# First attention stage of a four-stage kernel: order of loads and first scores, one transposition of the encoder rows, own scores on VectorE, order of the row weights

### What does this kernel compute?

```python
d = encoder_hc.shape[-1]
w1, w2, w3 = (w_sim[:d], w_sim[d:2 * d], w_sim[2 * d:])
Sim = (encoder_hc @ w1)[:, :, None] + (decoder_hq @ w2)[:, None, :] + jnp.einsum('bid,bjd->bij', encoder_hc * w3, decoder_hq) + b_sim[0]
A = jax.nn.softmax(Sim, axis=2)
hq_hat = jnp.einsum('bij,bjd->bid', A, decoder_hq)
Batt = jax.nn.softmax(jnp.max(Sim, axis=2), axis=1)
hc_bar = jnp.einsum('bi,bid->bd', Batt, encoder_hc)[:, None, :]
hc_hat = jnp.broadcast_to(hc_bar, encoder_hc.shape)
feats = jnp.concatenate([encoder_hc, hq_hat, encoder_hc * hq_hat, encoder_hc * hc_hat], axis=-1)
hcq = feats @ W_qv + b_qv
...
x = x + _L0_xattn_ref(_layernorm(x, axis=-1), ctx_1024, L0_xattn_w_sim, L0_xattn_b_sim, L0_xattn_W_qv, L0_xattn_b_qv)
```

### What does the change do?

The loads are issued in the order in which the first batch wants them (first 512 rows of x, the head of the constants, ctx of batch 0 in halves, then the rest of x), `raw` has two buffers, and the statistics are made for the first batch and then for the other three. The scores of the first batch's four tiles go to `sc`, `av`, `ex` and `sc`; six matmuls into `tp` stand ahead of them. The encoder rows are transposed once, and ScalarE keeps a copy in one of three `enc_t`. Own scores become a VectorE multiply and sum along the row, with `w1` spread to all partitions (a new input `w_row`). The steps of the row weights stand between parts of the values, and the projection is cut into pieces with waits of their own. The loop is written out for each batch. The diff is cut to its core; lines taken out are those of the functions printed above.

```diff
--- before.py
+++ after.py
...
+def stats_chain(nc, m, dve, stat, sqrt_done, cols=slice(0, T), steps=0, roots=1):
+
+    mean_e, m2_e, mean_o, m2_o = (m.bn[:, cols, k] for k in (1, 2, 4, 5))
...
-        raw = sb("raw", [P, KD * M])
+        raw = [sb(f"raw{q}", [P, KD * M]) for q in range(2)]
-        enc_t = sb("enc_t", [P, KD, S])
+        enc_t = [sb(f"enc_t{q}", [P, KD, S]) for q in range(3)]
...
+        wrow = sb("wrow", [P, D])
+        own = sb("own", [P, T])
-        av = [ps(f"av{q}", [P, S]) for q in range(2)]
+        av = ps("av", [P, KD * S])
...
+        def bank(b, t):
+
+            return (sc, av, ex, sc)[t] if b == 0 else sc
...
             @block.sync
             def _(sp):
+                def load(n):
...
+                    for half in range(2):
+                        if n >= 2:
+                            sp.wait_ge(s["raw_lo"], 2 * (n - 2) + half + 1)
+                        if n % 2 == 0:
+                            sp.dma_start(raw_of(n, half), dram["ctx_t"][half * P:(half + 1) * P, b * M:(b + 1) * M]
+                                         ).then_inc(s[f"raw_in0{half}"], 16)
...
+                sp.dma_start(m.x[:, FIRST, :], dram["x"][0:S, :].rearrange("(t p) d -> p t d", p=P)).then_inc(s["x_in0"], 16)
+                sp.dma_start(m.const[:, 0:C_THR], dram["const"][:, 0:C_THR]).then_inc(s["head_in"], 16)
+                sp.dma_start(wsim[:], dram["w_sim"]).then_inc(s["wsim_in"], 16)
+                load(0)
+                sp.dma_start(m.x[:, REST, :], dram["x"][S:B * S, :].rearrange("(t p) d -> p t d", p=P)).then_inc(s["x_in1"], 16)
+                load(1)
+                sp.dma_start(m.const[:, C_THR:C_END], dram["const"][:, C_THR:C_END]).then_inc(s["const_in"], 16)
+                sp.dma_start(bsim[:], dram["b_sim"].partition_broadcast(P)).then_inc(s["w_in"], 16)
+                sp.dma_start(wrow[:], dram["w_row"].partition_broadcast(P)).then_inc(s["w_in"], 16)
+                sp.dma_start(bqv[:], dram["b_qv"].partition_broadcast(P)).then_inc(s["w_in"], 16)
+                load(2)
+                sp.dma_start(wqv[:], dram["W_qv"].rearrange("(c p) d -> p c d", p=P)).then_inc(s["w_in"], 16)
+                load(3)
+                sp.wait_ge(s["zero_ready"], 1)
+                for k in range(2):
+                    sp.dma_start(dram["ybuf"][k * ROWS:k * ROWS + T * P, :].rearrange("(t p) d -> p t d", p=P),
+                                 zero[:].unsqueeze(1).broadcast_to([P, T, D])).then_inc(s["ybuf_zero"], 16)
+                for n in range(4, 2 * B):
+                    load(n)
                 sp.wait_ge(s["ybuf_zero"], 32)
...
-                    pe.wait_ge(s["exp_done"], b * TB + t + 1)
+                    if b or t == LAST:
+                        pe.wait_ge(s["exp_done"], b * TB + t if b else 1)
+                    elif t == 2:
+                        pe.wait_ge(s["enc_t_ready"], KD)
...
+                    of_hq = [(hq_t, [wqv[:, KD + k, :] for k in range(KD)])] * KD
+                    of_enc = [(enc_t[b % 3], [wenc[:, k, :] for k in range(KD)])] * KD
+                    of_prod = [(prod_t, [wqv[:, 2 * KD + k, :] for k in range(KD)])] * KD
+
+                    pe.wait_ge(s["w_in"], 64)
+                    pe.wait_ge(s["hc_ready"], b + 1)
+                    pe.wait_ge(s["hq_a"], b + 1)
+                    pe.wait_ge(s["hq_d"], b + 1)
+                    piece(0, True, False, of_hq)
                     pe.wait_ge(s["wenc_ready"], b + 1)
+                    piece(0, False, False, of_enc)
+                    piece(2, True, False, of_hq + of_enc)
                     pe.wait_ge(s["prod_ready"], b + 1)
+                    piece(0, False, True, of_prod)
+                    piece(1, True, True, of_hq + of_enc + of_prod).then_inc(s["proj_done"], 1)
+                    piece(2, False, True, of_prod)
+                    piece(3, True, True, of_hq + of_enc + of_prod).then_inc(s["proj_done"], 1)
+
...
+                def turn_maximum(p):
+
+                    pe.wait_ge(s["mrow_ready"], p + 1)
+                    if p < B - 1:
+                        pe.wait_ge(s["enc_t_ready"], (p + 2) * KD)
+                    if p:
+                        pe.wait_ge(s["x_ready"], p * 2)
+                    nc.tensor.transpose(ex[0:1, 8:8 + P], mrow[:], ident).then_inc(s["mrow_tp"], 1)
+
+                def spread_maximum(p):
+                    pe.wait_ge(s["const_in"], 16)
+                    pe.wait_ge(s["ngmax1_ready"], p + 1)
+                    nc.tensor.matmul(ex[:, 136:137], m.const[0:1, C_ONES:C_ONES + P], ngmax1[:],
+                                     start=True, stop=True).then_inc(s["ngmax_bc"], 1)
...
+                pe.wait_ge(s["head_in"], 16)
+                pe.wait_ge(s["enc_ready"], TB)
+                turn_enc(0)
+                pe.wait_ge(s["raw_hi"], 1)
+                for _ in range(6):
+                    nc.tensor.matmul(tp[0][:], ct_hi[0][:, 0, 0:P], ct_hi[0][:, 0, 0:S], start=True, stop=True)
+
+                scores(0, 0)
+                scores(0, 1)
+                scores(0, 2)
+                turn(0)
+                scores(0, 3)
+                turn(1)
+                pe.wait_ge(s["enc_ready"], 2 * TB)
+                pe.wait_ge(s["exp_done"], 3)
+                turn_enc(1)
+                turn(2)
+                values(0, 0, 0)
+
+                for b in range(1, B + 1):
+                    p, now, more = b - 1, b < B, b < B - 1
+
                     if now:
+                        scores(b, 0)
+                    turn(p * TB + 3)
+                    turn_maximum(p)
+                    values(p, 0, 1)
+
+                    if now:
+                        scores(b, 1)
+                    spread_maximum(p)
+                    if now:
+                        turn(b * TB)
+                    values(p, 1, 0)
+
+                    if now:
+                        scores(b, 2)
+                        turn(b * TB + 1)
+                    weighted_rows(p)
+                    values(p, 1, 1)
+
+                    if now:
+                        scores(b, 3)
+                        turn(b * TB + 2)
+                    if more:
+                        pe.wait_ge(s["enc_ready"], (b + 2) * TB)
+                        pe.wait_ge(s["hc_ready"], p + 1)
+                        turn_enc(b + 1)
+                    if now:
+                        values(b, 0, 0)
+                    if more:
+                        pe.wait_ge(s["u_ready"], b * KD + 2 * KD)
+                        pe.wait_ge(s["enc_t_ready"], b * KD + 2 * KD)
+                    project(p)
...
+                def keep_enc(b, k, order):
+                    act.wait_ge(s["enc_tp"], b * KD + k + 1)
+                    if order:
+                        act.wait_ge(s["u_ready"], b * KD + k + 1)
+                    nc.scalar.activation(enc_t[b % 3][:, k, :], ex[:, k * 512:(k + 1) * 512], ACT.Copy).then_inc(s["enc_t_ready"], 1)
+
+                def u_high(b):
+                    keep_enc(b, 1, False)
                     for k in range(KD):
...
+                    keep_enc(b, 0, True)
...
+                act.wait_ge(s["head_in"], 16)
+                root(FIRST, 6)
+                split_high(0, ct_hi[0])
+                u_high(0)
+                split_high(1, cn_hi[0])
+                root(REST, 13)
+
+                exponential(0, 0)
+                exponential(0, 1)
+                high_parts(0)
+                exponential(0, 2)
+                split_high(2, ct_hi[1])
+                high_parts(1)
+                exponential(0, 3)
+                u_high(1)
+                high_parts(2)
...
+                def own_scores(b):
+
+                    for t in range(b * TB, (b + 1) * TB):
+                        dve.wait_ge(s["enc_ready"], t + 1)
+                        if t:
+                            dve.wait_ge(s["own_ready"], t)
+                        apart(m, dve)
+                        nc.vector.tensor_tensor_reduce(out=dot[:], in0=enc[b % 2][:, t % TB, :], in1=wrow[:], scale=1.0,
+                                                       scalar=0.0, op0=ALU.mult, op1=ALU.add,
+                                                       accum_out=own[:, t:t + 1]).then_inc(s["own_ready"], 1)
 
...
+                dve.wait_ge(s["x_in0"], 16)
+                for t in range(TB):
+                    nc.vector.bn_stats(m.bn[:, t, :], m.x[:, t, :]).then_inc(s["bn_done"], 1)
+                dve.wait_ge(s["bn_done"], TB)
+                stats_chain(nc, m, dve, s["stat"], s["sqrt_done"], FIRST, 0, 1)
+                norm_enc(0)
+                dve.wait_ge(s["wsim_in"], 16)
+                make_u(0)
+                u_low(0)
+                dve.wait_ge(s["x_in1"], 16)
+                for t in range(TB, T):
+                    nc.vector.bn_stats(m.bn[:, t, :], m.x[:, t, :]).then_inc(s["bn_done"], 1)
+                dve.wait_ge(s["bn_done"], T)
```

(189 more changed lines are left out.)

273 lines of the change are left out of this document (82 added, 191 removed).

### Where does the old version spend its time?

The page is one execution under the profiler, slowest core; times in us unless marked ns, Lnnn a source line. Parts: engine busy times, 40 slices in busy tenths (PEclk is TensorE's granted clock), DMA queues, the critical chain, the costliest instruction groups (busy, mean ns, idle before and its releaser), DMA issues. The chain is left out here.

```text
span 1078.5 us, 19681 instructions
## 1 busy us (share of the span) xinstructions
PE 911.1 (84%) x6248; PEld 804.9 (75%) x6249; DVE 624.1 (58%) x1368; ACT 511.2 (47%) x1097; POOL 421.2 (39%) x352
## 2 busy tenths in 40 slices
PE   0579989977699997058999989897778999999996
PEld 0468979866499996047778778786648999999995
DVE  2456354326655556847878878786755444444443
ACT  1243233115344443047768767664744555555552
POOL 0445243100255553063625536321032555555542
PEclk9989999986799999579999999999689999999998
DMA  5352110007466663530001100000965666666662
GB/s 176 93 181 79 37 42 2 1 1 249 132 215 228 231 232 105 162 131 11 30 21 43 37 20 21 1 26 21 319 233 179 197 198 195 195 199 200 207 193 34
DMA packets 67570, 131.46 MB, mean 122 GB/s; under 512 B 7824, under 2 KB 50192, under 8 KB 62384
## 3 DMA queue, kind: packets, MB, share of 16 engines
q1 hardware_dynamic: 55024, 110.13, 30.0%
q0 software_dynamic: 12480, 20.48, 8.1%
HBM read 108.95 MB, written 21.64 MB: 121 GB/s over the span
## 5 line engine op out<-in xcount | busy, mean ns | idle before, releaser
L1604 PEld LDWEIGHTS d_hps<-d_xg_t,d_xw 128*128 128x128 f32 x1248 | 149.2, 196 | 7.1 <-DVE d_xg_t L1786 5.7
L1604 PE MATMUL d_hps<-d_xg_t,d_xw 128*128 128x128 f32 x1248 | 149.8, 280 | 5.0 <-DVE d_xg_t L1786 5.0
L1513 ACT ACTIVATE x<-d_hps,b 128x128 f32<-128x128 f32 x312 | 89.0, 368 | 123.9 <-PE d_hps L1604 118.9
L683 POOL TENSOR_SCALAR c_prob<-c_prob,c_rinv 128x1024 f32<-128x1024 f32 x64 | 71.4, 1123 | 140.8 <-DVE c_rinv L1083 140.4
L1614 PE MATMUL d_yps<-d_w,d_hid_hi 128*128 x312 | 116.8, 406 | 2.3 <-DVE d_hid_lo L1795 2.3
L1439 POOL DMA_INDIRECT out_x<-d_y,d_take_slot x39 | 67.3, 1725 | 111.1 <-DVE d_y L1823 60.7
L1090 DVE TENSOR_TENSOR c_pt_lo<-c_tp,c_pt_hi 128x512 fp32r<-128x512 f32 x128 | 82.1, 683 | 5.0 <-ACT c_pt_hi L939 4.7
L1617 PE MATMUL d_yps<-d_w,d_hid_lo 128*128 x312 | 82.0, 283 | 0.0
L1076 DVE CUSTOM_DVE_ANT_0 c_prob<-c_sc,c_minf 128x1024 f32<-128x1024 f32 x64 | 75.6, 1219 | 8.4 <-PE c_sc L750 6.3
L1604 PEld LDWEIGHTS b_hps<-b_xg_t,b_w 128*128 128x128 f32 x624 | 76.6, 195 | 4.6 <-issue 2.4
L1604 PE MATMUL b_hps<-b_xg_t,b_w 128*128 128x128 f32 x624 | 78.4, 280 | 1.3 <-DVE b_xg_t L1783 0.7
(11 more groups left out here) (344 smaller groups left out, 2223.7 us busy)
## 6 DMA issues: line engine op xcount, KB each, us to landing
d_xw<-in_w SPq DMA_DIRECT2D x39, 1024.0 KB
b_w<-in_w SPq DMA_DIRECT2D x47, 512.0 KB, 7.5
d_w<-in_w SPq DMA_DIRECT2D x8, 1024.0 KB, 11.6
a_raw<-in_ctx_t SPq DMA_DIRECT2D x4, 1024.0 KB, 5.4
a_raw<-in_ctx SPq DMA_DIRECT2D x4, 1024.0 KB, 5.5
ybuf<-a_zero SPq DMA_DIRECT2D x2, 2048.0 KB, 14.2
b_ysum<-ybuf SPq DMA_DIRECT2D x8, 512.0 KB, 8.3
c_ctx_t<-in_ctx_t SPq DMA_DIRECT2D x14, 256.0 KB, 3.1
```

The costliest lines, as they stand in the source:

```text
L683: nc.gpsimd.tensor_scalar(prob[w][:], prob[w][:], rinv[:, w:w + 1], 1.0, ALU.mult, ALU.mult).then_inc(s["prob_ready"], 1)
L1513: op = nc.scalar.activation(hid[q][:, h * FH + c, :], src[:, c, :], ACT.Gelu_apprx_tanh, bias=b1[:, ds(e, 1), h * FH + c])
L1604: mm = nc.tensor.matmul(hps[j % 2][h][:, c * P:(c + 1) * P], w1[j % WL][:, k, at:at + P], xg_t[j % 2][:, k, :], start=(k == 0), stop=(k == ...
```

### How long did it take before?

| what | us |
|---|---|
| median of three runs | 1081.75 |
| time of the profiled execution | 1080.48 |
| its span | 1078.5 |
| TensorE busy in the span | 911.1 (84%) |
| TensorE busy from 0 to 40 us of the span | 7.19 |
| TensorE busy from 40 to 62 | 13.03 of 22, granted clock 0.77 |
| TensorE busy from 81 to 120 | 36.68 of 39, granted clock 0.96 |
| TensorE busy from 120 to 162 | 38.03 of 42, granted clock 1.00 |
| TensorE busy from 162 to 200 | 38.00 of 38, granted clock 0.96 |
| statistics of the 16 tiles of x start, and run for | 10.53, 5.33 |
| last addition to x of the third batch starts | 207.16 |

### What was predicted before the run?

TensorE was taken to bound the first attention's middle batches and to wait at the start. Start 17 + first batch 12 + TensorE's lost work 10 + shorter end 2 = 41 us; 1081.75 - 41 = 1041 us, range 1026 to 1058.

### Did it help?

New time over old: 0.9678, so faster.

The changed kernel takes 1045.12 us (median of four runs; 1044.04 to 1049.85) against 1081.86 us (four runs, 1077.28 to 1082.20), a ratio of 0.9678 with a 95% interval from 0.9638 to 0.9718: 36.7 us less. The span of the profiled execution falls from 1078.5 to 1042.2 us, by 36.3. The last addition to x of the first attention starts at 203.15 us; before, it started at 237.65. So 34.5 us of the 36.3 are won inside the stage that was changed.

The account below looks back on a forecast made before the run.

Parts of the forecast that it names:

- the start: Start of the first attention: first scores at 16 or 17 us instead of near 33.5; 17 us gained.
- the first batch: First batch of the first attention: exponential waits go and more matmuls run at full clock; 12 us gained.
- The full clock: First batch: more matmuls run at the full clock, counted within the 12 us and given no size of its own.
- TensorE's lost work: First attention: TensorE loses the second transposition and own scores, 12.2 us of overlapping records, of which 10 us are counted.
- the shorter end: End of the last batch: without the second transposition and own scores in its chain, 2 us more gained.
- the row products on VectorE: VectorE takes 16 row products, 19 us at 1188 ns each, mostly in idle time.
- The later stages: Behind the first attention: they simply start earlier, so the whole 41 us is on the path.
- The strongest way to the other side: VectorE's in-order queue: row products, first batch's statistics and normalisation stall TensorE in every batch; gain eaten, near 1085 us.

### Why was the prediction right in sum and wrong in one term?

The forecast was 1041 us, from 1026 to 1058; measured are 1045.12 us, 36.7 us less than before where 41 were forecast. The main cause is the start and the first batch: with the order of loads and statistics put back and the first batch's scores in one PSUM place again, and all the rest of the change kept, the kernel took 0.9966 of the time of the kernel before, against 0.9678 with the whole change, and the stage ended 30.2 us later, of the 34.5 us that the change had won there. That run's second batch began 3.0 us later than in the kernel before, so some 27 of the 30.2 us are the start and the first batch, as the two timelines also give (16.1 + 10.9); the other 7.5 were won behind them.

- The start was forecast at 17 us, because the first scores need a quarter of x and the first ctx, and neither VectorE's first product nor GpSimd's first split needs the last weights. The first scores came at 17.4 us instead of 33.5, 16.1 us earlier. With the start alone put back the first scores came 15.5 us later and the stage ended 17.2 us later: the earlier start lies on the path in full. That the time came out as forecast is in part luck. The forecast added GpSimd's split to an arrival of ctx near 10 us; ScalarE was at work on ctx by 8.6 us and the split was done at 14.6, and what TensorE then waited for were the low parts of u (the weighted, transposed encoder rows, which the scores multiply with ctx), the end of VectorE's and ScalarE's chain behind the normalisation. Without the six matmuls that fill the time it waited 3.0 us for them, and the first scores came at 17.5 us.
- The first batch was forecast at 12 us, from scores that no longer wait for exponentials. Between its first scores and those of the second batch the kernel takes 25.0 us instead of 35.9, 10.9 less. The waits and their chain are what was saved: with one place alone put back, scores of the second tile wait 5.8 us for an exponential and the stage ends 15.8 us later. The full clock, which the forecast counted beside them, is not shown to add by itself: without the six matmuls ahead of the scores the first tile takes 5.3 us instead of 2.9, and the stage ends within 0.2 us of the same point. With one place the second tile's matmuls ran at 0.63 us instead of 0.39 inside the chain, so there the clock is a part of the 15.8 us that was not parted from the rest.
- TensorE's lost work, the second transposition and the own scores, was forecast at 10 us and the shorter end at 2, together 12. From the second batch's first scores to the end of the stage only 7.5 us were won. **This is the step that failed**, and with it the sentence that the row products on VectorE, reckoned at 19 us, fall mostly in idle time; they took 10.6 us, but stood in the way. In batches 1 and 2 four of them stand in VectorE's queue ahead of the fourth tile's maximum; one of the four takes 2.36 us, because GpSimd's product runs beside it. The maximum starts 4 us late, the projection waits 5.4 us each time, and behind the wait the granted clock is 0.80 and 0.82. Those two stretches became 2.8 and 0.7 us longer, the last two 4.2 and 6.7 us shorter. With the own scores moved behind the low parts of u, where VectorE waits for the projection anyway, the waits fell to 2.4 us, the granted clock behind them rose to 1.00 in batch 1 and to 0.87 in batch 2, and the stage ended 7.25 us earlier: 14.6 us were then won behind the second batch's first scores, more than the 12 that were forecast. The time was 1038.97 us, with an interval that overlaps that of the changed kernel. With the own scores left out the stage ended 1.3 us earlier still. So their price was their place and not their length. How much of the gain is the second transposition, how much the own scores and how much the new order of row weights and projection is open: none of them was put back alone.
- What remains of that wait, 2.4 us, ends with ScalarE's copy of the transposed rows, which the projection overwrites. That the copy is what releases it is read from the times: in the changed kernel, with the own scores moved and with them left out, the projection of both batches starts 0.1 us after the copy's end. It was not tried by itself.
- The later stages were forecast to start earlier and to stay as they are; they took 1.8 us less. Between profiles whose later stages are the same code this stretch differs by some 4 us (838.8 to 843.2), so the 1.8 us say nothing.
- The strongest way to the other side, VectorE's queue stalling TensorE in every batch, did happen in two batches, but made them only 3.5 us longer than before (2.8 + 0.7) and left most of the gain.

The Trainium skill says in "SBUF — State Buffer", section "Terms", that VectorE and GpSimd share a pair of ports that one instruction holds to its end, so that the other engine stands still. The trace agrees: the row product that begins at 70.25 us ends at 72.61, right behind GpSimd's product (69.89 to 72.33), while its three neighbours take 0.41 to 0.43 us; with the own scores moved away from GpSimd's product all four take 0.42 to 0.43.

### What carries over to other kernels?

Work that is moved off the busiest engine costs by where it stands in the other engine's queue: look for the instruction behind it, and ask whether the busiest engine waits for that one. Here four row products, three of 0.4 us and one stretched to 2.4, put ahead of a maximum, made a wait of 2.4 us into one of 5.4, in two batches; put where their engine waited anyway, all 16 cost about a microsecond. In a pipeline that has yet to fill, count the chain, not the engines: more places for results paid here, 15.8 us of the stage, where something late (the statistics) would otherwise have stood in series with the tiles.

### What did the runs show of the hardware?

A VectorE instruction that reads two tiles from SBUF can take several times its length beside GpSimd: the low parts of u took 5.57 us for two in the first batch, beside GpSimd's split and addition, and 1.41 us in the next. The matmuls of the first scores run at 0.63 us and then at 0.39 without the six matmuls ahead of them, and at 0.39 almost from the start with them; in this kernel that moved the end of the stage by 0.2 us. A wait of 2.4 us ahead of the projection was followed by matmuls at the full rate in batch 1 (1.10 us for the first four records) and at the slower one in batch 2 (2.04 us).
